# Reordering score copies, turned-block copies and transposes in the ScalarE and TensorE programs of a top-k attention stage

### What does this kernel compute?

```python
Q = (x_text @ Wq).reshape(Bb, Tt, H, DH)
K = (x_vision @ Wk).reshape(Bb, Gg, H, DH)
scores = jnp.einsum('bthd,bghd->bhtg', Q, K) / np.sqrt(DH)
scores = jnp.where(vision_mask[:, None, None, :], scores, -jnp.inf)
topv, topi = jax.lax.top_k(scores, K_TOP)
probs = jax.nn.softmax(topv, axis=-1)
attn = jnp.zeros_like(scores).at[bi, hi, ti, topi].set(probs)
attn_mean = attn.mean(axis=1)
V = x_vision @ Wv
c_t = jnp.einsum('btg,bgd->btd', attn_mean, V)   # the kernel forms attn_mean @ x_vision here and applies Wv later
```

### What was edited?

Only the order of calls in the `turn` of ScalarE (first hunks) and in that of TensorE (last hunks) is changed; the work of each engine is the same.

```diff
@@ scalar: turn(n, b)
                     if live(n - 1):
                         count_kept(n - 1, 1 - b, 0)
+                    if live(n - 2):
+                        copy_turned(n - 2, b, 0)
                     if live(n - 3):
                         copy_context(n - 3)
-                    if live(n - 2):
-                        copy_turned(n - 2, b, 0)
-                    if live(n - 1):
-                        copy_flags(n - 1)
                     if live(n):
                         copy_scores(n, b, 1, 0)
                     if live(n - 2):
                         copy_turned(n - 2, b, 1)
                     if live(n - 1):
+                        copy_flags(n - 1)
+                    if live(n):
+                        copy_scores(n, b, 1, 1)
+                    if live(n - 1):
                         sums_of_exps(n - 1, 1 - b)
+                    if live(n):
+                        copy_scores(n, b, 1, 2)
+                    if live(n - 1):
                         probabilities(n - 1, 1 - b, 0)
                         probabilities(n - 1, 1 - b, 1)
                     if live(n - 2):
                         copy_turned(n - 2, b, 2)
-                    if live(n):
-                        copy_scores(n, b, 1, 1)
+                        copy_turned(n - 2, b, 3)
                     if live(n - 1):
                         probabilities(n - 1, 1 - b, 2)
-                    if live(n - 2):
-                        copy_turned(n - 2, b, 3)
-                    if live(n - 1):
                         probabilities(n - 1, 1 - b, 3)
                     if live(n):
-                        copy_scores(n, b, 1, 2)
                         copy_scores(n, b, 1, 3)
                     if live(n - 2):
                         copy_turned(n - 2, b, 4)
...
                     if live(n - 2):
                         copy_turned(n - 2, b, 5)
+                        copy_turned(n - 2, b, 6)
                     if live(n + 1):
                         copy_scores(n + 1, 1 - b, 0, 0)
...
                         copy_scores(n + 1, 1 - b, 0, 6)
-                    if live(n - 2):
-                        copy_turned(n - 2, b, 6)
                     if live(n):
                         count_kept(n, b, 3)
@@ tensor: turn(n, b)
                     if live(n):
                         scores(n, b, 1, 0)
+                    if live(n - 2):
+                        turn_attention(n - 2, b, 2)
                     if live(n - 1):
                         flags(n - 1)
+                    if live(n):
+                        scores(n, b, 1, 1)
+                        scores(n, b, 1, 2)
                     if live(n - 2):
                         times_context(n - 2, b, 0)
-                        turn_attention(n - 2, b, 2)
-                    if live(n):
-                        scores(n, b, 1, 1)
-                    if live(n - 2):
                         turn_attention(n - 2, b, 3)
-                    if live(n):
-                        scores(n, b, 1, 2)
-                    if live(n - 2):
                         times_context(n - 2, b, 1)
+                        turn_attention(n - 2, b, 4)
                     if live(n):
                         scores(n, b, 1, 3)
                     if live(n - 2):
-                        turn_attention(n - 2, b, 4)
                         times_context(n - 2, b, 2)
                         turn_attention(n - 2, b, 5)
...
                         scores(n + 1, 1 - b, 0, 5)
+                    if live(n - 1):
+                        turn_attention(n - 1, 1 - b, 0)
+                    if live(n + 1):
                         scores(n + 1, 1 - b, 0, 6)
                     if live(n - 2):
                         times_context(n - 2, b, 5)
                         times_context(n - 2, b, 6)
                     if live(n - 1):
-                        turn_attention(n - 1, 1 - b, 0)
                         turn_attention(n - 1, 1 - b, 1)
```

### What did one profiled run look like?

How to read it: one execution, slowest core, us unless ns; L and a number is a source line. 1 busy time by engine, 2 the same in 40 slices (tenths; PEclk the granted TensorE clock), 3 DMA queues, 4 the chain that set the end, 5 groups by cost and what they waited for, 6 DMA issues and landing times. The chain is left out here.

```text
span 4116.8 us, 53264 instructions
## 1 busy us (share of the span) xinstructions
PE 3156.8 (77%) x16624; PEld 1979.0 (48%) x16624; DVE 3056.7 (74%) x7599; ACT 2242.9 (54%) x2905; POOL 1502.0 (36%) x1174
## 2 busy tenths in 40 slices
PE   7545858887886778878957787499999999846766
PEld 3222424444443444445635555377777777613333
DVE  7699999999999999965599997234434443469996
ACT  4575858888985898861123333033332332247774
POOL 0034536655664566640020110113333323206664
PEclk9756878888887788888978999799999999967898
DMA  8700000000000000003213343534344443331111
GB/s 320 266 6 8 12 5 12 10 11 10 9 12 7 10 9 12 7 6 114 74 30 82 87 97 91 151 124 132 121 127 129 128 128 97 92 95 32 58 44 55
DMA packets 264316, 290.46 MB, mean 71 GB/s; under 512 B 55452, under 2 KB 177438, under 8 KB 263012
## 3 DMA queue, kind: packets, MB, share of 16 engines
q1 hardware_dynamic: 240728, 254.05, 20.4%
q10 hardware_dynamic: 20268, 18.34, 1.5%
q0 software_dynamic: 3040, 14.94, 0.9%
HBM read 218.82 MB, written 68.45 MB: 70 GB/s over the span
## 5 line engine op out<-in xcount | busy, mean ns | idle before, releaser
L1094 PE MATMUL up<-ctx,attnT 128*128 128x384 f32 (+1 forms) x1664 | 718.5, 588 | 41.0 <-ACT attnT L966 41.0
L1066 PE MATMUL score<-KT,q 64*128 64x512 f32 (+1 forms) x1792 | 389.4, 529 | 377.4 <-ACT S L928 282.9
L823 DVE MAX8 cand<-S 128x8 f32<-128x146 f32 (+1 forms) x2816 | 601.2, 295 | 59.3 <-ACT S L928 40.2
L782 POOL TENSOR_TENSOR S<-S 128x512 f32<-128x512 f32 (+1 forms) x224 | 424.7, 1931 | 351.4 <-DVE S L828 351.4
L1094 PEld LDWEIGHTS up<-ctx,attnT 128*128 128x128 f32 (+1 forms) x1664 | 368.3, 232 | 318.0 <-issue 161.0
L828 DVE SCALAR_TENSOR_TENSOR S<-S,tops,E 128x3202 f32<-128x3202 f32 x128 | 472.8, 3757 | 14.6 <-ACT E L957 14.6
L1066 PEld LDWEIGHTS score<-KT,q 64*128 64x128 f32 x1792 | 176.8, 240 | 579.8 <-ACT S L928 440.6
L928 ACT ACTIVATE S<-score 128x1024 f32<-128x1024 f32 (+1 forms) x448 | 403.1, 931 | 90.9 <-PE score L1066 90.4
L2137 DVE TENSOR_TENSOR ff_gelu<-ff_whole,ff_gelu 128x512 fp32r<-128x512 f32 x128 | 98.3, 768 | 429.7 <-ACT ff_gelu L2264 429.7
L935 ACT ACTIVATE E<-S,below 128x3202 bf16<-128x3202 f32 x128 | 379.6, 2966 | 39.6 <-DVE below L865 18.7
L957 ACT ACTIVATE E<-S,ebias 128x3202 f32<-128x3202 f32 x128 | 376.2, 2963 | 22.5 <-DVE S L828 12.3
(11 more groups left out here) (360 smaller groups left out, 5877.0 us busy)
## 6 DMA issues: line engine op xcount, KB each, us to landing
s_hankel<-scratch_K SPq DMA_DIRECT2D x128, 256.0 KB, 4.3
ff_w_low<-scratch_w1l SPq DMA_DIRECT2D x112, 256.0 KB, 2.6
ff_w_low<-scratch_w2l SPq DMA_DIRECT2D x112, 256.0 KB, 2.7
xt_prep<-in_x SPq DMA_DIRECT2D x8, 1024.0 KB, 7.5
scratch_xt<-xt_prep SPq DMA_DIRECT2D x8, 1024.0 KB, 7.4
next_prep<-in_ffn_w_t POOLq DMA_DIRECT2D x8, 1024.0 KB, 11.4
q<-scratch_qt SPq DMA_DIRECT2D x128, 64.0 KB, 1.9
mod_xt<-in_x_turned SPq DMA_DIRECT2D x32, 256.0 KB, 2.6
```

Source lines behind the costliest of these rows:

```text
L782: nc.gpsimd.tensor_tensor(S[:, b, 0, chunk(j)], S[:, b, 0, chunk(j)], S[:, b, 1, chunk(j)], ALU.add).then_inc(s["summed01"], 1)
L823: nc.vector.max(cand[:, h, 8 * k:8 * k + 8], S[:, b, h, k * SEG:min((k + 1) * SEG, G)])
L1066: last = nc.tensor.matmul(score[bank(p, j)][:, e, 0:w], lhsT=q[at, b, part, h // 2, :], rhs=KT[at, h // 2, chunk(j)], start=(part == 0), s ...
L1094: last = nc.tensor.matmul(up[:, 0:DV], lhsT=attnT[0:w, e, c - 4 * g, :], rhs=ctx[0:w, c, :], start=(c == 0), stop=(c == GC - 1))
```

### How long did it take before?

| | |
|---|---|
| time, median of 3 | 4118.62 us (4118.43 to 4118.88) |
| the profiled execution's own time, its span | 4118.62 us, 4116.8 us |
| mean granted TensorE clock | 0.858 |
| busy in 800 to 1200 us of the span (attention) | DVE 371.97, ACT 355.31, PE 324.64, POOL 248.33 us |
| busy in 400 to 800 us | DVE 369.48, ACT 322.82, PE 297.57, POOL 212.59 us |
| VectorE idle before `segments`, put down to ScalarE's copies, 400 to 1600 us | 22.3 us in 26 waits, the longest 1.3 us |
| ScalarE copy of a score chunk (L928) | 931 ns mean |
| four transposes of one group (L1084), at 928.01 us | 0.60 us |

### What happened to the run time?

The kernel now needs 1.5% more time.

The changed kernel takes 4177.99 us (median of 4, 4176.39 to 4183.41) against 4118.75 us: a ratio of 1.0146, with a 95% interval of 1.0134 to 1.0158. It is slower by 59 us, which lies above the range of the prediction.

What follows compares the result with a forecast made beforehand. The prediction took the attention to be bound by a ring of engines with VectorE nearly full. 21 turns at 1.1 + 0.65 us less 7 times 0.4 give about +34 us, taken as 32: 4150 us, between 4112 and 4172.

Steps and rivals of the forecast that it cites:

- Direction and ring: Attention's steady turns: a ring of engines, VectorE nearly full; the change shortens nothing on it, 0.78 chance of slower.
- its rival: Attention: the ring has more slack, earlier copies clear most of VectorE's 22.3 us wait; about 4098 us, chance of faster 0.14.
- The early transposes: TensorE transposes group 0 before the last score chunk, whose copy comes about 0.65 us later in each of 21 turns.
- The second link: ScalarE puts two score copies ahead of the first exp, about 1.5 us later; keep_top slips by about 1.1 us.
- The loop's end: One turn in four, where the ring has slack: earlier pair 1 copies remove a wait of some 0.4 us.
- the fourth turn: The turn at the loop's end, counted 7 times, with a gain of 0.4 us each.
- The sum: Attention loop: 21 turns at 1.1 + 0.65 us, less 7 times 0.4 us, about +34 us, taken as 32.

### Why the kernel became slower, and where the prediction missed

**The main cause.** Each steady turn of the attention is bound by a ring: VectorE's keep_top frees GpSimd's sums, these free TensorE's score chunks, ScalarE copies them, and VectorE's `segments`, `thresholds` and keep_top follow. The change lengthens it twice. TensorE transposes group 0 ahead of the last score chunk, so `segments` starts 3.81 us behind GpSimd's second pass instead of 2.75; this alone, put into the kernel before, took it from 4121.2 to 4156.9 us. And ScalarE copies the flags 1.0 us later, so VectorE's `check`, which reads them, idles 1.39 instead of 0.37 us and keep_top starts 16.35 us behind `segments` instead of 15.32; the change without the early transposes took 4145.2 us against 4121.3. 35.7 and 24.0 us add to the 59 us of the whole. Not all of it is the ring's. From the first `segments` to the last keep_top the traces have 27.9 us more with the early transposes alone, 24.4 us more without them and 52.3 us more with both. The rest is behind the last keep_top, 9.8 us in the changed kernel's trace: in the last turn the early transposes wait for the last sum ahead of 5.2 us of context products that TensorE had done meanwhile, and the next stage starts 4.0 us later. How the other 6 us or so of it arise is open; the kernels without the early transposes do not have them.

**Direction and ring: right.** The prediction said slower, because VectorE's apparent 22.3 us of waiting in 1200 us was the end of a ring that the change makes longer and nowhere shorter. The runs bear this out, and its rival, that earlier pair 1 copies clear that wait, fell: the wait grew to 44.8 us.

**The early transposes: right mechanism, wrong size.** The step priced them at 0.65 us a turn, from a row in which four transposes took 0.60 us. They took 1.12 us here, and the link measured 1.06 us, and 1.58 us in the turn behind the loop's end. Over the seven passes of the loop the early transposes alone cost 24.6 us, where 21 turns at 0.65 us are 13.7. The row of 0.60 us stood in a stretch with a granted clock of 1.00 (2.4 GHz); at the place where the transposes were moved to, behind six score chunks, it is 0.50 (1.2 GHz). The trace before showed it: at 913.3 to 914.15 us, right where the last chunk ran, the clock was 0.50. The Trainium skill's page "TensorE: Matmul & The Clock Gate", Part 1, says that the clock passed to the array depends on how busy it has been of late, with 1.2 and 2.4 GHz as its two levels; the rows here agree with the two levels. How the 1.06 us divide: the wait for GpSimd's third pass alone, without the transposes, cost 0.3 us a turn and took the kernel to 4131.1 us. The prediction took 0.96 us for the first add of that pass, a seventh of 6.71 us; but the seventh add has 130 keys and not 512, and the first one took 1.09 us. No run gave the transposes the full clock; that the clock makes about 0.5 us of the link is worked out from 1.12 less 0.60.

**The second link: right size by luck, wrong member.** The step said that the first exp, behind two score copies, comes 1.5 us later, has 0.56 us to spare and so moves keep_top by 1.1 us (the difference is 0.94). The exp did come 1.51 us later, and keep_top moved by 1.03 us, but the flags copy moved it. With the score copies (and a turned copy) alone put back behind the exps the kernel stayed at 4179.4 us, and VectorE's idle time in `check` at 1.39 us; with the flags copy alone put back it fell to 4167.0 us and the exp became what ended the wait, 0.53 us; with both put back it was 4148.3 us. So the two are nearly tied: the flags first, and the exp, which alone costs 0.45 us a turn, close behind. The prediction did not price the flags copy at all, though the diff moved it behind a score copy and a turned copy. It had nothing to spare: `thresholds` began 1.67 us behind the start of the flags copy before and 1.69 us after, so that the copy's delay of 1.0 us went into the ring whole.

**The loop's end: wrong sign.** The step gave the fourth turn a gain of 0.4 us, as the ring has slack there. It lost 0.48 us. Slack was there for links that VectorE waits for at the next `segments`, but a later keep_top is VectorE's own program and shifts all behind it: 1.06 us more from `segments` to keep_top, 0.58 us less from there to the next `segments`, most of it where the wait of 0.36 us ahead of the late ones is gone. That wait is the 0.4 us which the prediction took off; it was right that it goes, and wrong that nothing else comes in that turn.

**The sum.** Predicted were 21 turns at 1.75 less 7 at 0.4 us, about 34 us. One pass measured 6.72 us more, where the sum has 4.85; seven passes are 47.0 us. The turns outside the loop, which the sum left out, gave 5.4 us, and what comes behind the last keep_top, which it put at nothing, 9.8 us. The last term matters: 47.0 and 5.4 us on the 4118.75 us of before are 4171 us, just inside the range that ended at 4172, while the kernel took 4178 us (these terms are from a traced execution of 4183 us, 5 us above the median, so the border is near). So the failed steps are the price of the early transposes (0.65 us a turn for 1.06 to 1.58), the fourth turn (a gain of 0.4 us for a loss of 0.48) and the two terms outside the seven passes of the loop, which were not priced.

### What carries over to other kernels?

Where several engines form a ring, price a reordering by the ring: list every call that moves later on each engine, and for each the slack of its reader, for two nearly tied calls hide each other and taking back one shows little (11 of about 30 us here). Read that slack from start to start, from the call to the instruction that follows its reader, in several turns: a row may give the wait as the engine's own "issue". Follow a reordering through the last turn too: a call that waits there holds up whatever it was moved ahead of. A short call whose result another engine reads before it can go on is worth placing ahead of long copies that nobody waits for yet. And take the duration of a moved TensorE operation from rows at the granted clock of the place it moves to, not of the place it comes from.

### What was not expected of the hardware?

Four transposes of the same shape took 0.66 us at a granted clock of 1.00 (896.21 us) and 1.12 us at 0.50 (937.97 us), 42 us apart. After the change TensorE idles 3.92 us ahead of its score chunks; the clock is 0.58 in their first 0.6 us and 0.50 behind it. In the kernel before that idle time is 0.89 us in one turn (952.74 us), the first chunk runs at 1.00, and the clock is 0.50 from the third chunk on; one turn earlier it is 0.72 in the fourth chunk and 0.50 from the fifth. In the turn behind the loop's end before, each of the first five chunks took 0.73 us, the length of one at full clock, and the stretch to `segments` was 2.23 us; with the early transposes alone the transposes take 1.11 us there too, and that turn lost 1.57 us. At the lower clock the chunks still keep up: six of them took 7.39 us, 1.23 us each, and GpSimd's pass that frees them, six whole adds and a short one, took 7.85 us. Only the transposes, for which the last chunk has to wait, show the loss.

The profile put VectorE's wait for the flags down to "issue"; in the kernel a read of the flags and a branch stand between their copy and the next VectorE instruction. In the turns shown here `thresholds` began 1.67 us behind the start of the copy where that stood 8.1 us behind the start of `segments`, and 1.69 us where it stood 9.1 us behind. Where it stood 7.7 us behind, VectorE idled 0.20 us.
